# A graph network in one kernel: edge sums scanned in one instruction a block, a node stage split around the last edge stage, and one edge stage moved earlier

**Profiler page.** The page is one execution under the profiler, slowest core; times in us unless marked ns, Lnnn a source line. Parts: engine busy times, 40 slices in busy tenths (PEclk is TensorE's granted clock), DMA queues, the critical chain, the costliest instruction groups (busy, mean ns, idle before and its releaser), DMA issues.

```text
span 4088.2 us, 48752 instructions
## 1 busy us (share of the span) xinstructions
PE 2780.5 (68%) x7590; PEld 1189.7 (29%) x7590; DVE 2447.3 (60%) x4063; ACT 2110.6 (52%) x3413; POOL 2270.4 (56%) x1885
## 2 busy tenths in 40 slices
PE   2963999943476992157887687656655999994541
PEld 1433222221122441112333322223222545552220
DVE  3976333364477887864556953543576777776750
ACT  0222656610133448687887655445422888884541
POOL 6777777788588840087830048760001888303777
PEclk9975999965588995578998788878876999997765
DMA  5358555463577984365554743375664344328740
GB/s 135 95 141 281 161 163 162 140 180 115 174 219 217 296 262 145 137 179 153 176 165 153 233 154 108 88 237 167 192 204 155 101 124 122 105 91 206 188 106 18
DMA packets 413306, 659.42 MB, mean 161 GB/s; under 512 B 110601, under 2 KB 335610, under 8 KB 413088
## 3 DMA queue, kind: packets, MB, share of 16 engines
q1 hardware_dynamic: 323760, 584.90, 46.6%
q0 software_dynamic: 89456, 73.61, 8.1%
HBM read 397.95 MB, written 290.42 MB: 168 GB/s over the span
## 4 chain that ended last, share of the span: by engine, by line
PE 36%; issue 18%; DVE 16%; POOL 15%; ACT 9%; DMA 4%; SPq 1%; DVEq 1%; POOLq 1%; ACTq 0%
PE banks L1010 27%; POOL gat L902 10%; DVE bufs L1946 5%; ACT bufs L1358 4%; DVE bufs L1951 4%; POOL out L969 3%; PE banks L1006 3%; PE banks L1023 3%; PE banks L1060 3%; ACT bufs L1360 2%; DVE bufs L1860 1%; ACT bufs L1536 1%; DVE bufs L2181 1%; DVE carry L1948 1%; DMA ov<-gat 1%
## 5 line engine op out<-in xcount | busy, mean ns | idle before, releaser
L902 POOL DMA_INDIRECT gat<-tab,gidx x1000 | 1332.6, 1333 | 350.2 <-issue 306.8
L1010 PE MATMUL banks<-bufs,mats 128*128 128x500 f32 (+1 forms) x1850 | 857.4, 689 | 214.0 <-DVE bufs L2289 95.3
L1951 DVE TENSOR_TENSOR bufs<-bufs 128x500 f32<-128x500 f32 x825 | 557.1, 679 | 275.5 <-DMA bufs<-rows 132.0
L1010 PE MATMUL banks<-bufs,C 128*128 128x500 f32 x800 | 455.5, 697 | 236.6 <-DVE bufs L1951 140.3
L902 POOL DMA_INDIRECT gat<-in_x,gidx x400 | 522.2, 1305 | 140.6 <-issue 128.8
L893 POOL COPY gidx<-src_info 125x16 int32 (+2 forms) x65 | 18.2, 279 | 983.2 <-DMA tab<-rows_out 979.1
L1010 PE MATMUL banks<-bufs,J 128*128 128x500 f32 x1050 | 533.3, 638 | 27.0 <-ACT bufs L1352 26.9
L1010 PEld LDWEIGHTS banks<-bufs,mats 128*128 128x128 f32 (+1 forms) x1850 | 279.6, 211 | 720.5 <-issue 232.2
L1358 ACT ACTIVATE bufs<-banks,cols 128x500 f32<-128x500 f32 x525 | 350.3, 667 | 194.8 <-PE banks L1010 194.6
L1860 DVE SCALAR_TENSOR_TENSOR bufs<-banks,cols,bufs 128x500 f32<-128x500 f32 x225 | 165.7, 736 | 407.7 <-ACT bufs L1360 407.0
L1000 PE MATMUL banks<-ident,bufs 128*125 128x128 f32 x600 | 163.8, 423 | 357.3 <-DVE carry L1948 198.7
(11 more groups left out here) (222 smaller groups left out, 3676.1 us busy)
## 6 DMA issues: line engine op xcount, KB each, us to landing
x<-bufs SPq DMA_DIRECT2D x200, 250.0 KB
bufs<-x SPq DMA_DIRECT2D x200, 250.0 KB
tab<-rows_out SPq DMA_DIRECT2D x125, 256.0 KB
rows_in<-ov SPq DMA_DIRECT2D x125, 256.0 KB
ov<-gat POOLq DMA_DIRECT2D x60, 512.0 KB, 4.0
bufs<-rows SPq DMA_DIRECT2D x200, 125.0 KB, 4.3
bufs<-in_xt SPq DMA_DIRECT2D x100, 250.0 KB
out<-rows_out SPq DMA_DIRECT2D x100, 224.0 KB
```

The source lines that it names most:

```text
L902: po.indirect_dma_start(dst[0:TILE, u, at, :], None, source, bass.IndirectOffsetOnAxis(ap=gidx[:, u, t:t + 1], axis=0), bounds_check=bound ...
L1010: return mm(dst, w, v, start=True, stop=True)
L1951: return v.tensor_tensor(out, a, b, op)
```

**Starting point.**

| what | value |
|---|---|
| time, median of three runs | 4086.62 us (4083.67 to 4091.36) |
| the profiled execution's own time, and its span | 4089.82 us, 4088.2 us |
| busy share of the span: PE, DVE, ACT, POOL | 68%, 60%, 52%, 56% |
| chain that ended last, by engine | PE 36%, issue 18%, DVE 16%, POOL 15%, ACT 9%, DMA 4% |
| node0: period of four chunks in the chain | 16.25 us (from about 403 us on) |
| node2: period of four chunks in the chain | 21.43 us (from about 3153 us on) |

**Reference program.**

```python
def gcn_conv(x, W, b, src, dst, n):              # layer 0, called twice with a relu between
    h = x @ W
    ...                                          # self loops are appended to src and dst
    deg = jax.ops.segment_sum(jnp.ones_like(d, dtype=h.dtype), d, num_segments=n)
    dinv = jnp.where(deg > 0, jax.lax.rsqrt(deg), 0.0)
    norm = dinv[s] * dinv[d]
    return jax.ops.segment_sum(h[s] * norm[:, None], d, num_segments=n) + b
...
x = _layernorm(x + _L0_gnn_ref(x, ...))          # two gcn_conv
x = _layernorm(x + _L1_gnn_ref(x, ...))          # gated edges, batch norms, softplus
x = _layernorm(x + _L2_gnn_ref(x, ...))          # segment_sum of x[src], matmul, batch norm, relu
x = _layernorm(x + _L3_gnn_ref(x, ...))          # two weighted gcn layers, sigmoid at the end
return x
```

**Change tried.** There are four parts. `scan` runs over both halves in one instruction: partitions 64 to 127 start from zero, and what the end of the first half adds to them is put on afterwards, by a multiplication with a resident mask (`head`) that 25 scans prepare once at the start. Stage h0 now runs between node0 and e1; it fetches the rows of pass xd itself and transposes them, stores them as XD, and d1 loads XD and no longer transposes. Node2 is cut in two: 64 chunks before e8, 36 chunks after it. E8 stores its rows to a buffer in DRAM (`OUT_E`), and POOL loads them back and scatters a block once as many groups of node chunks are stored as that block needs (`needed`, `s_nodes_out`). In e7 and e8 the order of the steps in a turn is also changed, and the addition of the residual in e8 moves from DVE into a second matmul.

```diff
+NODE2_FIRST = 64
...
+        P_h0 = Phase(sems, BLOCKS, {"tr": 1, "evd": 1, "hid": 1, "relu0": 1, "relu1": 1, **LN}, {"ld": 1, "st": 2})
...
-        P_d1 = Phase(sems, BLOCKS, {"tr": 1, "evd": 1, "vec": 3, "hid": 1, "relu0": 1, "relu1": 1, "g": 1, "sum": 4, **LN},
-                     {"ld": 2, "lf": 3, "st": 2})
+        P_d1 = Phase(sems, BLOCKS, {"vec": 3, "hid": 1, "relu0": 1, "relu1": 1, "g": 1, "sum": 4, **LN},
+                     {"ld": 1, "lf": 4, "st": 1})
...
+                P_h0.free(sp, "tr", i, u)
+                gathered(sp, "xd", i, u)
+                yield rows(0, u), XDR[P_h0.at(i, u), :, :]
+
+            def store(i, u):
+                n = P_h0.at(i, u)
+                P_h0.wait(sp, "evd", n)
+                yield XD[n, :, :], P_h0.B["in0"][:, u, :]
+                P_h0.wait(sp, "out", n)
+                yield X1H[n, :, :], P_h0.B["o0"][:, u, :]
+            run(P_h0, (("ld", load),), store)
+            P_h0.all_done(sp)
...
+            def last_nodes(P, first):
+
+                def load(i, u):
+                    P.free(sp, "vec", i, u)
+                    yield P.B["in0"][:, u, :], X2[P.at(i, u) + first, :, :]
+
+                def store(i, u):
+                    P.wait(sp, "evrow", P.at(i, u))
+                    chunk = out.rearrange("(k p t) f -> k p (t f)", p=TILE, t=TILES)[P.at(i, u) + first, :, :]
+                    yield chunk[0:112, :], flat(u)[0:112, :]
+                    yield chunk[112:TILE, :], flat(u)[112:TILE, :]
+
+                def done(i):
+
+                    for u in range(4):
+                        P.stored(sp, "st", i, u)
+                    sp.sem_inc(s_nodes_out, 1)
+
+                run_groups(P, load, store, done)
+                P.all_done(sp)
+
+            last_nodes(P_node2a, 0)
...
+                P_e8.wait(sp, "evrow", n)
+                yield OUT_E[n, :, :], flat(u)
+
+            run(P_e8, (("ld", load), ("lf", late), ("lx", last)), store)
+            P_e8.all_done(sp)
+
+            last_nodes(P_node2b, NODE2_FIRST)
...
-            P_node2.all_done(po)
             base = copies[0]
-
-            def body(i, us):
-                for u in us:
-                    n = 4 * i + u
-
-                    scattered(po, i, u)
-                    po.tensor_copy(gidx[:, u, :], idx_last[:, bass.ds(n * TILES, TILES)]).then_inc(s_gcopy, 1)
-                    sems.wait(po, s_gcopy, base + n + 1)
-                    P_e8.wait(po, "evrow", n)
-                    for t in range(TILES):
-                        po.indirect_dma_start(
-                            out, bass.IndirectOffsetOnAxis(ap=gidx[:, u, t:t + 1], axis=0),
-                            rows_out[0:TILE, u, t, :], None, bounds_check=NODES - 1, oob_is_err=False)\
-                          .then_inc(s_final[u], 16)
-            in_groups(po, FOURS, body)
+            po.wait_ge(s_need, 3)
+
+            def fetch_rows(k):
+
+                i, u = divmod(k, 4)
+                scattered(po, i, u)
+                P_e8.landed(po, "st", i, u)
+                po.dma_start(gat[:, u, :, :].rearrange("p t f -> p (t f)"), OUT_E[k, :, :]).then_inc(s_rows_back[u], 16)
+                po.tensor_copy(gidx[:, u, :], idx_last[:, k * TILES:(k + 1) * TILES]).then_inc(s_gcopy, 1)
+
+            for k in (0, 1):
+                fetch_rows(k)
+            for k in range(BLOCKS):
+                if k + 2 < BLOCKS:
+                    fetch_rows(k + 2)
+                i, u = divmod(k, 4)
+                po.wait_ge(s_rows_back[u], 16 * (i + 1))
+                po.wait_ge(s_gcopy, base + k + 1)
+                groups = po.value_load(needed[0:1, 4 * k + 3:4 * k + 4], min_val=1, max_val=NODE_CHUNKS // 4)
+                sems.wait(po, s_nodes_out, groups)
+                for t in range(TILES):
+                    po.indirect_dma_start(
+                        out, bass.IndirectOffsetOnAxis(ap=gidx[:, u, t:t + 1], axis=0),
+                        gat[0:TILE, u, t, :], None, bounds_check=NODES - 1, oob_is_err=False)\
...
+                P_h0.landed(pe, "ld", i, u)
+                P_h0.free(pe, "out", i, u)
+                to_features(at_bank(P_h0, u, 0), rows_in[0][:, u]).then_inc(P_h0.s("tr"), 1)
+
+            def hid(i, u):
+                P_h0.wait(pe, "evd", P_h0.at(i, u))
+                hidden(P_h0, u, "in0").then_inc(P_h0.s("hid"), 1)
+
+            def y(i, u):
+                P_h0.wait(pe, "relu0", P_h0.at(i, u))
+                P_h0.wait(pe, "relu1", P_h0.at(i, u))
+                mm(at_bank(P_h0, u, 0), C[:, :], P_h0.B["in0"][:, u, :], start=True, stop=False)
+                back(P_h0, u, 0, "w2ca", "w2cb", "a", "b", more=True).then_inc(P_h0.s("y"), 1)
+
+            def var(i, u):
+                variance(P_h0, i, u, 1)
+
+            in_turn(pe, P_h0, [(2, y), (3, var), (1, hid), (0, tr)])
+            P_h0.all_done(pe)
...
-            in_turn(pe, P_d1, [(0, tr), (1, hid), (3, var), (2, y), (1, g)])
+            in_turn(pe, P_d1, [(1, hid), (3, var), (2, y), (1, g)])
...
-            in_turn(pe, P_e7, [(0, hid), (2, h), (2, rows)])
+            in_turn(pe, P_e7, [(2, h), (3, rows), (0, hid)])
...
-                P_e8.wait(pe, "add", P_e8.at(i, u))
-                one(at_bank(P_e8, u, 1), C[:, :], P_e8.B["c"][:, u, :]).then_inc(P_e8.s("y"), 1)
+                P_e8.landed(pe, "lx", i, u)
+                P_e8.wait(pe, "sig", P_e8.at(i, u))
+                acc(at_bank(P_e8, u, 1), (C[:, :], P_e8.B["in1"][:, u, :]), (C[:, :], P_e8.B["c"][:, u, :])).then_inc(P_e8.s("y"), 1)
...
-            in_turn(pe, P_e8, [(3, var), (1, g), (2, y), (0, tr), (3, rows)])
+            in_turn(pe, P_e8, [(1, g), (3, var), (4, rows), (2, y), (0, tr)])
+            P_e8.all_done(pe)
+            node2(P_node2b)
...
-                for h in (0, 1):
-                    lo, hi = slice(64 * h, 64 * h + 64), slice(64 - 64 * h, 128 - 64 * h)
-                    part(2 * h + 1, v.tensor_tensor_scan(out=out[lo, u, :], data0=flags(0, n, lo), data1=msg[lo, u, :],
-                                                         initial=carry[lo, 0:1], op0=ALU.mult, op1=ALU.add))
-                    part(2 * h + 2, v.tensor_copy(carry[hi, 0:1], out[lo, u, COLS - 1:COLS]))
+                low, high = slice(0, 64), slice(64, 128)
+                part(1, v.tensor_tensor_scan(out=out[:, u, :], data0=flags(0, n), data1=msg[:, u, :],
+                                             initial=carry[:, 0:1], op0=ALU.mult, op1=ALU.add))
+                part(2, v.tensor_copy(joined[high, 0:1], out[low, u, COLS - 1:COLS]))
+                part(3, v.scalar_tensor_tensor(out=out[high, u, :], in0=head[high, bass.ds(n, 1), :].rearrange("p o c -> p (o c)"),
+                                               scalar=joined[high, 0:1], in1=out[high, u, :], op0=ALU.mult, op1=ALU.add))
+                part(4, v.tensor_copy(carry[low, 0:1], out[high, u, COLS - 1:COLS]))
+
+            v.memset(none[:, :], 0.0).then_inc(s_head, 1)
+            dv.wait_ge(s_head, 1)
+            for k in range(BLOCKS):
+                v.tensor_tensor_scan(out=head[:, k, :], data0=flags(0, k), data1=none[:, :], initial=1.0,
+                                     op0=ALU.mult, op1=ALU.add).then_inc(s_head, 1)
+            dv.wait_ge(s_head, 1 + BLOCKS)
...
-            in_turn(dv, P_e7, [(2, times), (1, sums)])
+            in_turn(dv, P_e7, [(3, times), (1, sums)])
...
-            def add(i, u):
-                P_e8.landed(dv, "lx", i, u)
-                P_e8.wait(dv, "sig", P_e8.at(i, u))
-                c = P_e8.B["c"][:, u, :]
-                tt(c, c, P_e8.B["in1"][:, u, :], ALU.add).then_inc(P_e8.s("add"), 1)
...
-            in_turn(dv, P_e8, [(2, add), (1, sums), (3, last), (0, source)])
+            in_turn(dv, P_e8, [(3, last), (1, sums), (0, source)])```
```

More of the change, by code:

```diff
@@ L19 @@
 BLOCKS = EDGES // PACK
-NODE2_EARLY = 32
 CHUNK_BUFFERS = 11
@@ L193, in gnn @@
     EA_S = dram("ea_sorted", EDGES + 2, D)
+    OUT_E = dram("out_edges", BLOCKS, ROWP, 512)
     EA_T = dram("ea_tiles", BLOCKS, ROWP, 512)
@@ L262, in gnn @@
         carry = sb("carry", [128, 1])
+        none = sb("none", [128, COLS], U8)
+        needed = sb("needed", [1, NAT], I32)
         row_var = sb("row_var", [TILE, 4, TILES])
@@ L266, in gnn @@
         turned = sb("turned", [128, 4, COLS], U8)
+        head = sb("head", [128, BLOCKS, COLS], U8)
+        joined = sb("joined", [128, 1])
         viol = sb("viol", [NAT, 1])
@@ L305, in gnn @@
                                     "evrow": 1}, {"ld": 2, "lf": 1, "st": 3})
-        P_h0 = Phase(sems, BLOCKS, {"hid": 1, "relu0": 1, "relu1": 1, **LN}, {"ld": 1, "st": 1})
         P_h1 = Phase(sems, BLOCKS, {"vec": 1, "act": 2, **LN, "h": 1, "mask": 1, "bnf": 1}, {"ld": 1})
@@ L314, in gnn @@
                                     "out": 1, "row": 1, "evrow": 1}, {"ld": 2, "lf": 2, "st": 3})
-        P_node2 = Phase(sems, NODE_CHUNKS, NODE2, {"ld": 1, "st": 2})
```

(103 more changed lines are left out.)

**Effect.** Run time went down by 4.4%.

The changed kernel takes 3910.39 us (median of four runs, 3904.55 to 3911.85), beside 4088.64 us for the kernel before on the same chip (4083.67 to 4091.36). The ratio is 0.9563, with a 95% interval from 0.9546 to 0.9579: 178 us less. The profiled execution has a span of 3907.8 us, against 4088.2 us, so the two traces differ by 180.4 us.

A forecast was written before the change was run, and what follows sets the result against it. Different things were taken to bound the changed stages: the scatter in e8, POOL's gather in e1, DVE in e3, e5 and e7. Terms -68 -117 +60 -25 -45 +5 = -190 us; predicted 3890 us, range 3800 to 3955.

The forecast's parts named there:

- h0's removal from the late part: Late in the kernel, in the stage's old place: moving it away removes its 117 us.
- The price of h0's new place: After node0: e1 would end near 1150, 60 us late; d1, without transposes, returns about 25 us.
- The shorter scan: Where DVE bounds, in e3, e5 and e7: 0.57 us less a block, some 40 us in all.
- A little for e7's new order: In that stage: a little gain beside the scan's some 40 us, 45 us in the sum.
- The masks: Mostly in front of e0: 25 scans or 31 us, DVE then catching up with the gather, plus 5 us.
- The split of the last node stage: At the end: e8 at 9 us a block, about 250 us; end at 4020, a gain of 68 us.
- The strongest way to the other side: In e8: colliding stores, reloads, scatters give 15 us a block; end grows 140 us, time about 4120 us.

The follow-up runs named there:

- e1: A stage of the kernel, not a run: the edge stage fed by GpSimd's gather; 296 us in the kernel before, 167 us in the changed kernel.
- e8: A stage of the kernel, not a run: 385.0 us with its scatter in the kernel before, 329.4 us in the changed kernel.
- e2: A stage of the kernel, not a run: 231.8 us in the kernel before, 236.4 us in the changed kernel.
- e3: A stage of the kernel, not a run: 181.7 us in the kernel before, 170.3 us with the new scan alone.
- e5: A stage of the kernel, not a run: 181.9 us in the kernel before, 170.4 us with the new scan alone.

**Why the total came near and several of its terms did not.**

The forecast was 3890 us; its terms add up to a fall of 190 us, which from the 4086.62 us before would be 3897. The measured fall is 178 us, to 3910.39. The main cause of the measured outcome is that stage h0 now runs while the next edge stage, e1, would have waited for GpSimd's gather: with h0 alone put back in its old place the kernel gained 79.1 us instead of 178.3, so the move is worth about 100 us. The second cause is the new order of steps in e7: with the old order alone restored the gain fell to 131.5 us, so it is worth 47 us. The kernel before with the new scan alone gained 36.7 us by the medians and 21.2 us by the spans of the two traces. Cutting node2 in two gave nothing, because a new order of steps in e8 took away what it brought. Point by point:

- **h0's removal from the late part, forecast at 117 us: right.** The stretch of 115.4 us is gone.
- **The price of h0's new place, forecast at 60 us in e1 less 25 in d1: too high.** It was +5 us for h0, e1 and d1 together. Before, VectorE (DVE) waited 122.8 us in e1 for rows that the gather had not delivered; e1 ended at 1116 us and not near 1090, where the forecast had put the end of the gather. The end of the last transfer was taken for the end of the stage. H0 ended at 971 us (forecast 962) and e1 took 167 us (forecast 188, from 962 to 1150). D1 gave 7 us back instead of 25, because VectorE's wait for the matmul g is the same as before (19.5 us before, 20.3 after), so the dropped transposes were hardly what held it. E2 took 4.6 us more, which was not forecast; with h0 put back it took 0.4 more.
- **The shorter scan, forecast at some 40 us in e3, e5 and e7: right in two of three.** A block's sum takes 2296 ns instead of 2806: 0.51 us less where 0.57 was said, as the masked addition took 740 ns and not 680. VectorE bounds e3 and e5, which fell by 11.3 and 10.3 us. In e7 the scan alone gave 7 us, as VectorE then waited longer for a matmul (52.7 us in all, 48.1 before).
- **"A little for e7's new order": the term that was far too small.** E7 fell by 59.7 us. The profile before had the reason: VectorE stood idle for 48.1 us in all, 25 times, in front of the product that follows the second matmul of a block, because that matmul began only when VectorE's turn had ended. Taking this product a turn later leaves 1.5 us of the wait.
- **The masks, forecast at 5 us: 3 to 10.** Up to the end of node0 the changed kernel took 9.6 us more than the kernel before, the kernel with the scan and masks alone 7.9, and the kernel with the variance first in e8, which is the same as the changed one up to there, 3.4. The forecast lies inside this spread.
- **The split of the last node stage, forecast at 68 us: nothing, +1.0 us.** Three of the four parts were as forecast: the first 64 chunks 363 us (forecast 355), the last 36 chunks 205 (208), the rest of the scatter 40 (54). The step that failed is the pace of e8, which was taken from VectorE's busy time: 9 us a block was said, 12.7 was measured, and the stage took 329 us instead of 250. The trace before had a better figure: while the scatter did not yet hold it, e8 ran at 10.3 us a block there. The diff also moved the matmul g ahead of the variance in TensorE's turn. G waits for the end of VectorE's turn (its steps between two blocks); with the variance behind it, the turns of TensorE, ScalarE and VectorE follow one another in a ring, and VectorE idles for 5.3 us a block. With the variance put first again, and nothing else altered, e8 took 267 us and the kernel 3850.6 us, a gain of 242.1 us. From the end of e7 to the end of the kernel it then took 873.8 us, where the kernel before took 936.9: 63 of the forecast 68 us were there, and this one change of order had used them up.
- **The strongest way to the other side, e8 at 15 us a block from colliding stores, reloads and scatters: not what happened.** E8 was slow, but with the same transfers it ran at about 10 us a block with the variance first. Nor does the 4120 us named for it follow from its terms: 140 us at the end and 60 more in e1, added to 3890, make 4090. The 15 us a block came from a misread row, too: of the 374 us given to the 200 old scatters (253.5 busy and 120.1 idle), 39.9 were the wait before the first one, and they ran from 3742.9 to 4085.4 us, 13.7 us a block.

So the total came near by luck, as errors offset each other: the two groups of stages that the order in e7 and the gather's shadow touch gave about 66 us more than forecast (36 in e3, e5 and e7 together, 30 in h0, e1 and d1), and the end gave 69 us less.

The Trainium skill, "PSUM — Partial Sum Buffer", section "Engine vs sequencer instructions", says that the queues of ScalarE, VectorE and GpSimd are strict first-in first-out and that matmuls start and complete in program order. The trace agrees: the variance began 1.8 us after g had started (3501.11 and 3499.28 us), though its input had been ready for 8 us.

**What to carry to other kernels.**

A stage whose busiest engine is busy for half of the time, as VectorE in e8 (174 of 329 us), may be bounded by a ring of waits: list, for every engine, what its first instruction of a turn waits for, and if that is the end of another engine's turn, put whatever doesn't need it ahead. A time per block taken from busy time is a lower bound; the pace of the same stage where nothing outside holds it is a better figure (10.3 us a block in e8, where busy time gave 8.1). The profile's column of idle time before a line (48 us in front of one product here) can price such an order change before it is made (47 us measured). Work that depends on nothing recent belongs where a stage waits for a gather; what it costs there is read from the wait, not from where the gather ends.

**What the runs showed of the hardware.**

A scan over 128 partitions took as long as one over 64 (1260 and 1255 ns): the second 64 partitions cost 5 ns, and the masked addition of 740 ns on 64 partitions is what the joined form pays.

In e8 ScalarE changes between the sigmoid and the logarithm and exponential in every block, and each change shows as one table load of 1.28 us. In the kernel with the variance first, a load begins as the instruction ahead of it ends (3486.29 + 0.62 = 3486.91), and the instruction behind it begins as the load ends (rows of its timeline; the load ends at 3486.93 + 1.28 = 3488.21):

```profile
3486.29 0.62 ACT L1448 ACTIVATE bufs<-bufs 128x500 f32<-128x500 f32 x1
3486.93 1.28 ACT L1737 ACT_TABLE_LOAD   x1
...
3488.22 0.68 ACT L1423 ACTIVATE bufs<-banks,cols 128x500 f32<-128x500 f32 x1
```

The Trainium skill, "ScalarE: Activation LUTs", section "What ACT_TABLE_LOAD costs", gives about 1283 ns for the load, which agrees, and about 1380 ns of drain besides; here the two differ, and the rows decide: they leave 0.03 us beside the load.

The same pair of matmuls in that kernel took 1.10 us behind an idle time of 1.81 us, at a granted clock of 1.00 (2.4 GHz), and 2.03 us behind one of 5.90 us, at 0.50 (1.2 GHz). In the changed kernel, where g waited 3.4 to 6.7 us in every turn, all 25 of these pairs in e8 took 2.03 or 2.04 us; with the variance first they took from 1.10 to 2.04, and one took 2.03 us behind an idle time of only 1.69. The granted clock of the whole stage was 0.80 there and 0.73 in the changed kernel.

```profile
3487.45 1.10 PE L1055 MATMUL banks<-bufs,mats 128*128 128x500 f32 x2 [1.81 <-DVE bufs L2445]
...
3498.35 2.03 PE L1055 MATMUL banks<-bufs,mats 128*128 128x500 f32 x2 [5.90 <-DVE bufs L2445]
```
